# Unused tiles between the groups of SBUF tiles of a graph attention kernel

## The edit

Three tiles that nothing reads or writes are allocated: 800 bytes in each partition ahead of the raw, high and low blocks, 224 bytes ahead of the group with qp_h and qp_l, and 192 bytes ahead of the group with wk_s, after which p_h, p_l, wm_h, wm_l and t_s lie. The order of all other tiles, every instruction and every transfer stay as they were. Relative to hi and lo, qp_h and qp_l move by 224 bytes, and p_h, p_l, wm_h and wm_l by 224 + 192 = 416 bytes, which is 160 modulo 256. Tiles of one group keep their distances.

```diff
--- before.py
+++ after.py
@@ -107,6 +107,7 @@
         minus_half, rs, shift = (sb(n, [G]) for n in ("minus_half", "rs", "shift"))
 
 
+        sb("gap_raw", [200], F32, ctx)
         raw = [sb(f"raw{k}", [PIECES, W]) for k in range(SLOTS)]
         hi = [sb(f"hi{k}", [PIECES, W], F32R) for k in range(SLOTS)]
         lo = [sb(f"lo{k}", [PIECES, W], F32R) for k in range(SLOTS)]
@@ -114,6 +115,7 @@
         top_rows = mag[:, 0, 0]
 
 
+        sb("gap_qp", [56], F32, ctx)
         with ExitStack() as score_phase:
             qp_h, qp_l = (sb(n, [C, ROWS], F32R, score_phase) for n in ("qp_h", "qp_l"))
             adj_s = sb("adj_s", [ADJ_SLOTS, PIECES, ROWS], F32, score_phase)
@@ -125,6 +127,7 @@
         bm_row = sb("bm_row", [D])
 
 
+        sb("gap_early", [48], F32, ctx)
         with ExitStack() as early:
             wk_s = sb("wk_s", [C, D], F32, early)
             wk_h, wk_l = (sb(n, [C, D], F32R, early) for n in ("wk_h", "wk_l"))
```

## What the kernel has to compute

```python
q = x @ Wq.T + bq
k = key @ Wk.T + bk
v = value @ Wv.T + bv
scores = q @ k.T / 4096 ** 0.5
s = scores * adj
s = where(abs(s) < 1e-5, -1e9, s)
a = softmax(s, axis=-1) @ v
y = x + a @ Wm.T + bm
out = layernorm(y)          # over the last axis, without gain or bias
```

## The kernel as it stood

| what | value |
| --- | --- |
| time, median of 3 runs | 230.63 us (230.54 to 230.77) |
| the profiled execution's span (slowest core, core 5) | 229.0 us |
| spans of the 8 cores | 227.8 to 229.0 us |
| mean granted TensorE clock of the cores | 0.995 to 1.000 |
| TensorE matmul busy | 222.6 us (97%), 994 instructions |
| TensorE weight load busy | 184.4 us (80%) |
| VectorE busy | 193.5 us (85%) |
| ScalarE busy | 118.7 us (52%) |
| chain that ended last | TensorE 93%, DMA 3%, VectorE 1%, issue 1% |

### One profiled run, no edit

The page is one execution under the profiler, slowest core; times in us unless marked ns, Lnnn a source line. Parts: engine busy times, 40 slices in busy tenths (PEclk is TensorE's granted clock), DMA queues, the critical chain, the costliest instruction groups (busy, mean ns, idle before and its releaser), DMA issues.

```text
span 229.0 us, 2557 instructions; the slowest of 8 cores (227.8 to 229.0 us)
## 1 busy us (share of the span) xinstructions
PE 222.6 (97%) x994; PEld 184.4 (80%) x994; DVE 193.5 (85%) x214; ACT 118.7 (52%) x135; POOL 20.4 (9%) x16
## 2 busy tenths in 40 slices
PE   8799999999999999999999999999999999999992
PEld 7588888888888888888888888888888888888881
DVE  3589989797099999998899999999999999843763
ACT  2359696553156765763324865655555566310422
POOL 0002300000000000000003006600000000005022
PEclk9999999999999999999999999999999999999999
DMA  7899974006999685773501943414150000000013
GB/s 175 269 327 342 325 248 163 0 3 173 279 312 323 215 284 175 258 218 152 183 0 25 277 138 112 139 44 122 66 183 0 0 3 0 0 0 0 3 46 137
DMA packets 10285, 32.74 MB, mean 143 GB/s; under 512 B 801, under 2 KB 929, under 8 KB 8226
## 3 DMA queue, kind: packets, MB, share of 16 engines
q1 hardware_dynamic: 10274, 32.58, 44.6%
HBM read 31.53 MB, written 1.05 MB: 142 GB/s over the span
## 4 chain that ended last, share of the span: by engine, by line
PE 93%; DMA 3%; DVE 1%; issue 1%; ACT 0%; POOL 0%; SPq 0%; POOLq 0%; ACTq 0%
PE bank L268 29%; PE bank L267 29%; PE bank L269 29%; DMA xw_s<-xw_in 3%; PE bank L284 1%; PE bank L292 1%; PE bank L288 1%; PE bank L402 0%; PE bank L399 0%; PE bank L406 0%; SPq L232 0%; DVE y L845 0%; DVE stats L853 0%; POOLq L90 0%; POOL rs L582 0%
## 5 line engine op out<-in xcount | busy, mean ns | idle before, releaser
L267 PE MATMUL bank<-qp_h,hi 128*128 128x512 f32 x128 | 49.8, 389 | 0.0
L268 PE MATMUL bank<-qp_l,hi 128*128 128x512 f32 x128 | 49.8, 389 | 0.0
L269 PE MATMUL bank<-qp_h,lo 128*128 128x512 f32 x128 | 49.8, 389 | 0.0
L267 PE MATMUL bank<-p_h,hi 128*128 128x512 f32 x124 | 48.2, 389 | 0.0
L268 PE MATMUL bank<-p_l,hi 128*128 128x512 f32 x124 | 48.2, 389 | 0.0
L269 PE MATMUL bank<-p_h,lo 128*128 128x512 f32 x124 | 48.2, 389 | 0.0
L595 DVE TENSOR_TENSOR lo<-raw,hi 128x1024 fp32r<-128x1024 f32 x34 | 41.9, 1240 | 0.1
L443 ACT ACTIVATE hi<-raw 128x1024 fp32r<-128x1024 f32 x34 | 35.4, 1046 | 6.1 <-DMA raw<-keyT_in 6.1
L508 ACT ACTIVATE mag<-t_s 128x1024 f32<-128x1024 f32 (+1 forms) x17 | 17.2, 1012 | 33.3 <-DVE t_s L700 33.3
L524 ACT ACTIVATE p_h<-t_s 128x1024 fp32r<-128x1024 f32 (+1 forms) x17 | 17.2, 1010 | 32.7 <-PE bank L269 32.6
L700 DVE TENSOR_TENSOR t_s<-bank,adj_s 128x1024 f32<-128x1024 f32 (+1 forms) x17 | 19.6, 1156 | 10.9 <-DMA adj_s<-adj_in 7.4
(11 more groups left out here) (101 smaller groups left out, 249.6 us busy)
## 6 DMA issues: line engine op xcount, KB each, us to landing
raw<-keyT_in SPq DMA_DIRECT2D x8, 1024.0 KB, 10.7
adj_s<-adj_in SPq DMA_DIRECT2D x8, 1024.0 KB, 8.8
raw<-value_in SPq DMA_DIRECT2D x8, 1024.0 KB, 6.4
xw_s<-xw_in SPq DMA_DIRECT2D x2, 512.0 KB, 8.9
wk_s<-Wk_in SPq DMA_DIRECT2D x4, 256.0 KB, 9.4
raw<-WmT_in SPq DMA_DIRECT2D x1, 1024.0 KB, 16.9
raw<-Wv_in SPq DMA_DIRECT2D x1, 1024.0 KB, 8.7
y<-x_in SPq DMA_DIRECT2D x1, 1024.0 KB, 7.0
```

Of the source, the lines that this page charges most:

```text
L267: pe.matmul(dst, ah, bh, start=start, stop=False, skip_group_check=True)
L268: pe.matmul(dst, ah, bl, start=False, stop=False, skip_group_check=True)
L269: return pe.matmul(dst, al, bh, start=False, stop=stop, skip_group_check=True)
```

## A guess before measuring

TensorE was taken to bound the kernel where the change acts. About 0.0055 us saved in each of 816 matmuls gives 4.5 us, so 230.6 - 4.5 = 226.1 us, range 220.5 to 231.2 us.

## Measured

The kernel now needs 2.5% more time.

The changed kernel takes 236.5 us where the kernel before takes 230.6 us: the ratio is 1.025, with a 95% interval of 1.0235 to 1.0269. It is slower, by 5.9 us. In the ratios here, executions in which one die ran at a lower clock are left out; without the one of the changed kernel its median is 236.4 us, 5.8 us above the kernel before.

A forecast was written before the change was run, and what follows sets the result against it.

The forecast's parts named there:

- TensorE sets the end: Scores and values: TensorE's matmuls follow one another without idle time, one starting every 0.227 us, at clock 1.00.
- the change adds no instruction, byte or wait: Whole kernel: only addresses move, for 384 score matmuls, 384 value matmuls and 48 of Wv by Wm.
- about 32 cycles beyond its 512 columns: Each matmul step: 545 cycles for 512 moving columns, so about 32 cycles, or 0.0137 us, lost.
- the likeliest case: Scores, values, Wv by Wm: a third to half of the loss removed, about 0.0055 us in each of 816, 4.5 us.
- a collision that a new distance would in part dissolve: 816 matmuls: moving read collides with the overlapping weight load; the new distance can dissolve it, at most 11.2 us.
- VectorE would bound the gain: Per pair of tiles: VectorE needs 4.86 us against 5.45 us of matmuls, 5.12 at best; its lag returns as TensorE waits.
- The way to a slower end: 816 matmuls: distance 0 already quiet, the new one costs 4 cycles more, 1.4 us, 232.0 us; slower by over 0.2%: 0.17.

## Review

### Why the prediction was wrong

The main cause of the measured slowdown: the change moved the moving tiles away from a distance of 0 modulo 256 bytes from the weights in SBUF. How fast matmuls of 128 x 128 fp32r weights by 512 columns follow each other depends on that distance, and the old 0 was the best of all that were tried. At 0 a step, from the start of one matmul to the start of the next, takes 226.7 ns; at 224 bytes, in the scores, 233.3 ns; at 160 bytes, in the values and in Wv by Wm, 234.3 ns. Over 384, 384 and 48 matmuls that is 2.55 + 2.92 + 0.36 = 5.8 us, and the time rose by 5.8 to 5.9 us, from 230.6 to 236.5 us. With the 800 bytes ahead of the blocks alone, which move the weights and the moving tiles together, the kernel took as long as before (ratio 0.9998, 0.9985 to 1.001). With these 800 bytes gone and the other two gaps kept it took 236.4 us, all of the loss. In a stretch of the values in which no other engine and no DMA was at work, six steps took 1.40 us after the change and 1.36 us before.

Step by step:

- That TensorE sets the end, without idle time through the scores and values, was right. It was busy 20 us of 20 at clock 1.00 before and after, so what the steps lost reached the end: 5.83 us in the stages, 5.8 to 5.9 us in the time.
- That the change adds no instruction, byte or wait, and touches 816 matmuls, was right: the loss lies in these three stages alone. In the product with Wk, whose operands moved together, the step stayed at 227 ns. The other wide matmuls are 132, and not 120-odd, which changes nothing in the sum.
- That a step of 227 ns holds about 32 cycles beyond its 512 columns was right as a reading. The Trainium skill's page "TensorE: Matmul & The Clock Gate", section "Back-to-back issue gap", gives 518 cycles or about 216 ns as the isolated gap for 512 columns. No stage of a trace here came down to that: the shortest mean step is 226.7 ns, 544 cycles.
- The step that failed is the term of the forecast: "I put the likeliest case at between a third and a half of the loss removed", 0.0055 us less for each of 816 steps, 4.5 us in all. It took the 32 cycles for a collision that a new distance would in part dissolve. The trace before had the distance 0 only, so it could not say which way another distance would go, and no row gave the size. The runs showed the opposite sign: at 32, 64, 128, 160 and 224 bytes the mean step grew, by 2.2 to 7.6 ns, here by 0.0067 us in the scores and 0.0076 us in the values. What the 32 cycles at distance 0 are stays open.
- The same page and section of the Trainium skill say that in a stream of weight loads and matmuls the spacing is set by both, pipelined. The traces fit that in so far as the step depends on where the weights of the load and the moving tile of the matmul lie against each other: 226.7 ns at distance 0, 233.3 ns at 224 bytes. The 131 ns that it names for 512 columns was not seen: 226.7 ns is the measured step here.
- That VectorE would bound the gain never came to bear, as there was no gain. With a slower TensorE its share fell from 85% to 82%.
- The way to a slower end was named rightly, that 0 is the quiet distance, but its price was an assumption of 4 cycles a step, 1.4 us. The runs show 16 to 18 cycles (6.7 to 7.6 ns), 5.8 us. The range, up to 231.2 us, left out even this way's own 232.0 us and ended 5.3 us below the measured time.

What stays open is how the two reads meet. Moving the low weights alone by 32 bytes, so that one operand pair in three was off, cost as much as if all were off: 233.3 ns a step, 235.9 us. In the values of that kernel the step grew by 5.7 ns after high weights by high moving tile, by 12.6 ns after high by low, while the low weights were being loaded, and by 1.6 ns after low by high, the only pair that was off. Moving every low tile by 32 bytes, so that a moving tile and the weights loaded during its matmul kept distance 0, still cost 5.5 ns a step in the scores and 4.5 ns in the values, 234.7 us. Neither "a matmul against its own weights" nor "a matmul against the next weights" gives these numbers, and that the same distances cost 1 ns more in the scores than in the values shows that something beside the distance modulo 256 counts, which no run isolates.

### What to carry to other kernels

Where matmuls run back to back, compare the step from start to start with the columns over the clock, and treat the SBUF placement of weights against moving tile as a parameter of it: in this kernel 3% of a step hung on it. Tiles that are all multiples of 256 bytes long, so that every distance is 0 modulo 256, gave the shortest mean step found; here gaps of 224 and 192 bytes between them cost 5.8 us that no wait showed. And when a profile holds only one value of the thing that a change varies, the direction is open: the range should reach as far the slower way as the faster way, or one should first run a second value.

### What the runs showed of the hardware

- The mean step of back-to-back matmuls, 128 x 128 fp32r weights by 512 columns, each with a weight load, depends on the distance from weights to moving tile modulo 256 bytes: 0 and 256 bytes 226.7 ns, 64 bytes 229 ns, 32, 128 and 224 bytes 233.3 ns, 160 bytes 234.3 ns. These are 544, 549, 560 and 562 cycles at 2.4 GHz. The address of the pair itself did not matter: both moved by 800 bytes, the step stayed at 226.7 ns. Nor did the work of the other engines: with all of them and the DMA queues idle the slower step was there too.
- It shows in no wait and hardly in the records: the mean record of a matmul went from 389 to 396 ns, that of a weight load stayed at 188 ns.
- It is not the sum of single pairs. With the low weights alone off, one pair in three, the mean step was the 233.3 ns of all three off, made of 232.4, 239.1 and 228.4 ns in the values. At 64 bytes from both the high and the low weights the three steps were 225.8, 229.2 and 231.7 ns.
